# A residual by accumulated transposes, split weight folds, keys normed on GpSimd, and new engine orders in a pre-norm attention and FFN block

**Trace summary.** How to read it: one execution, slowest core, us unless ns; L and a number is a source line. 1 busy time by engine, 2 the same in 40 slices (tenths; PEclk the granted TensorE clock), 3 DMA queues, 4 the chain that set the end, 5 groups by cost and what they waited for, 6 DMA issues and landing times.

```text
span 86.4 us, 2431 instructions
## 1 busy us (share of the span) xinstructions
PE 76.8 (89%) x791; PEld 64.5 (75%) x791; DVE 74.3 (86%) x255; ACT 72.3 (84%) x253; POOL 55.4 (64%) x108
## 2 busy tenths in 40 slices
PE   4999978999999999999989999999999999977300
PEld 1357635959797998899979999898888888856200
DVE  4369999999999999899895998998979887999970
ACT  5284799999999999998995999767799878799940
POOL 5879686098980837359998898987866994030000
PEclk9999999999999999999999999999999985555555
DMA  0988967930899949400493000070070299949984
GB/s 6 286 249 268 379 238 222 404 106 11 93 141 124 131 50 145 56 0 0 54 145 44 0 8 0 1 124 0 11 119 2 42 175 181 191 117 196 337 313 163
DMA packets 9793, 11.09 MB, mean 128 GB/s; under 512 B 947, under 2 KB 6454, under 8 KB 9782
## 3 DMA queue, kind: packets, MB, share of 16 engines
q0 software_dynamic: 5312, 4.20, 36.3%
q1 hardware_dynamic: 4032, 6.49, 21.9%
q10 hardware_dynamic: 438, 0.26, 1.0%
HBM read 4.66 MB, written 2.10 MB: 78 GB/s over the span
## 4 chain that ended last, share of the span: by engine, by line
ACT 41%; PE 29%; POOL 16%; issue 5%; DVE 4%; DVEq 1%; ACTq 0%; POOLq 0%
ACT norm_sb L697 8%; PE bank L1418 7%; POOL r L445 6%; PE bank L1267 6%; ACT rise_by L678 6%; PE bank L1399 6%; ACT exp_k L596 5%; POOL r L461 5%; ACT k_sb L600 4%; ACT exp_q L592 4%; ACT norm_sb L578 4%; ACT hT L588 3%; PE bank L1431 3%; ACT norm_sb L628 3%; POOL xb_sb L429 2%
## 5 line engine op out<-in xcount | busy, mean ns | idle before, releaser
L697 ACT ACTIVATE norm_sb<-xb_sb,shift,gain 128x128 f32<-128x128 f32 x32 | 13.2, 481 | 0.1
L1376 PE MATMUL bank<-M_sb,qT 128*128 128x128 f32 x64 | 12.5, 277 | 0.0
L1377 PE MATMUL bank<-back,hT 128*128 128x128 f32 x64 | 12.4, 275 | 0.0
L483 POOL DMA_DIRECT2D x_sb<-xb_sb x8 | 7.7, 1298 | 4.7 <-ACT x_sb L652 4.7
L1418 PE MATMUL bank<-ones,reach 128*16 128x1 bf16 x256 | 9.9, 164 | 0.3
L955 DVE SCALAR_TENSOR_TENSOR xb_sb<-bank,r,xb_sb 128x128 f32<-128x128 f32 x32 | 9.0, 342 | 1.3 <-issue 1.3
L652 ACT ACTIVATE x_sb<-bank,r 128x128 f32<-128x128 f32 x32 | 9.6, 369 | 0.2
L1376 PEld LDWEIGHTS bank<-M_sb,qT 128*128 128x128 f32 x64 | 9.7, 192 | 0.0
L628 ACT ACTIVATE norm_sb<-bank 128x128 f32<-128x128 f32 x32 | 8.5, 287 | 1.5 <-PE bank L1377 1.3
L1377 PEld LDWEIGHTS bank<-back,hT 128*128 128x128 f32 x64 | 9.7, 192 | 0.0
L1399 PE MATMUL bank<-wz_c,hT 128*128 128x129 f32 x64 | 9.7, 286 | 0.0
(11 more groups left out here) (151 smaller groups left out, 214.3 us busy)
## 6 DMA issues: line engine op xcount, KB each, us to landing
xb_sb<-in_L_attn_x_dram SPq DMA_DIRECT2D x4, 512.0 KB, 5.0
xb_sb<-beta_sb POOLq DMA_DIRECT2D x4, 512.0 KB, 6.5
x_sb<-xb_sb POOLq DMA_DIRECT2D x8, 256.0 KB, 4.7
x_sb<-in_L_attn_x_dram SPq DMA_DIRECT2D x7, 256.0 KB, 5.8
out_dram<-x_sb SPq DMA_DIRECT2D x7, 256.0 KB, 2.1
x_sb<-in_L_attn_x_dram SPq DMA_DIRECT2D x2, 128.0 KB, 2.7
out_dram<-x_sb SPq DMA_DIRECT2D x1, 128.0 KB, 1.9
out_dram<-x_sb ACTq DMA_DIRECT2D x1, 128.0 KB, 1.9
```

Of the source, the lines that this page charges most:

```text
L697: last = nc.scalar.activation(norm_sb[:, t], xb_sb[:, t], ACT.Identity, bias=shift3[:, t:t + 1], scale=gain3[:, t:t + 1])
L1376: nc.tensor.matmul(o, qT[:, u, t * P:(t + 1) * P], M_sb[:, b], start=True, stop=False)
L1377: last = nc.tensor.matmul(o, hT[:, u, t * P:(t + 1) * P], back[:], start=False, stop=True)
```

**Old kernel.**

- time, median of 3 runs: 88.5 us (88.17 to 88.67)
- span of the profiled execution: 86.4 us
- TensorE busy: 76.8 us (89%)
- VectorE busy: 74.3 us (86%)
- ScalarE busy: 72.3 us (84%)
- GpSimd busy: 55.4 us (64%)
- granted TensorE clock, mean: 0.909
- chain that ended last: ScalarE 41%, TensorE 29%, GpSimd 16%, issue 5%, VectorE 4%

**Task.**

```python
def attn(x):                      # 16 heads of depth 8, linear attention
    q = elu(x @ Wq + bq) + 1
    k = elu(x @ Wk + bk) + 1
    k = k / sqrt(sum(k * k, per head) + 1e-6)
    a = (q @ k.T) @ (x @ Wv + bv)          # per head, no softmax
    y = x + a @ Wo + bo
    return layernorm(y, eps=1e-6) * gamma + beta

def ffn(x):
    s = x @ w_router                       # one score per row
    top = top_k(s, 768 of 1024)            # per batch
    return x.at[top].set(gelu(x[top] @ w_block))

x = x + attn(layernorm(x))
x = x + ffn(layernorm(x))
```

**Modification.** The residual h enters y by a transpose of hT that is accumulated in PSUM ahead of the product with M. The centred bo is worked out on VectorE from a mask `centre` and added, with 1, to every copy of hT; the added part is taken out again by the folded weights of q and k (`off_lift`) and, for the 1, by a -1 in the squares and in the gamma step. Wk and Wq are folded apart, each with its own transfer, and Wv is loaded last. GpSimd norms the keys of six halves in place of four. The GELU table is loaded by an instruction of its own. The warm-up has 8 products in place of 11, and the order of the calls is new on every engine.

```diff
-    KEYS_BY = "PDPDPDPD"
+    KEYS_BY = "PPPPPDPD"
-    BUSY = 11
+    BUSY = 8
 # GpSimd
             def first_masks():
                 nc.gpsimd.memset(minus_half[:], -0.5)
...
+                nc.gpsimd.tensor_scalar(centre[:], ident[:], 1.0, -1.0 / D, ALU.mult, ALU.add).then_inc(centre_set, 1)
+                nc.gpsimd.memset(mean[:], 1.0 / D).then_inc(mean_set, 1)
+            rank_counts()
             first_masks()
-            rank_counts()
...
+            head_masks()
             add_beta(0)
             norm_keys(0)
-            head_masks()
+            norm_keys(1)
             add_beta(2)
+            add_beta(3)
+            add_beta(1)
             norm_keys(2)
-            add_beta(1)
+            norm_keys(3)
             norm_keys(4)
             roots2(0)
             roots2(1)
             roots3(0)
-            add_beta(3)
+            norm_keys(6)
             roots2(2)
             roots3(1)
-            norm_keys(6)
             roots2(3)
 # ScalarE
-            act.dma_start(w_sb[:, 0:P], wq).then_inc(qk_in, 16)
-            act.dma_start(w_sb[:, P:2 * P], wk).then_inc(qk_in, 16)
+            act.dma_start(w_sb[:, P:2 * P], wk).then_inc(wk_in, 16)
+            act.dma_start(bo_all[:], bo.partition_broadcast(P)).then_inc(bo_in, 16)
             act.wait_ge(bias_zero, 1)
-            for n, vec in enumerate((bq, bk, bv)):
-                act.dma_start(bias_rows[0:1, n * P:(n + 1) * P], vec.unsqueeze(0)).then_inc(bias_in, 16)
+            act.dma_start(bias_rows[0:1, P:2 * P], bk.unsqueeze(0)).then_inc(bk_in, 16)
+            act.dma_start(w_sb[:, 0:P], wq).then_inc(wq_in, 16)
+            act.dma_start(bias_rows[0:1, 0:P], bq.unsqueeze(0)).then_inc(bq_in, 16)
+            act.dma_start(bias_rows[0:1, 2 * P:3 * P], bv.unsqueeze(0)).then_inc(bv_in, 16)
...
-            def copy_back():
-                act.wait_ge(back_full, 1)
-                nc.scalar.copy(back[:], bank_of(("rp", 0))[:, 0:P]).then_inc(back_set, 1)
...
             def copy_hT(u):
                 act.wait_ge(h_full, u)
-                nc.scalar.copy(hT[:, u], bank_of(("h", u))).then_inc(hT_done, 1)
+                nc.scalar.activation(hT[:, u], bank_of(("h", u)), ACT.Identity, bias=lift[:, 0:1]).then_inc(hT_done, 1)
...
+            def gelu_table():
+                nc.scalar.preload_act_table_set("gelu_apprx_tanh_and_others")
 # VectorE
+            def lift_by_bo():
+                dve.wait_ge(centre_set, 1)
+                dve.wait_ge(bo_in, 16)
+                nc.vector.scalar_tensor_tensor(out=bo_terms[:], in0=bo_all[:], scalar=1.0, in1=centre[:], op0=ALU.mult,
+                                               op1=ALU.mult, accum_out=bo_c[:, 0:1]).then_inc(bo_centred, 1)
+                dve.wait_ge(bo_centred, 1)
+                nc.vector.scalar_tensor_tensor(out=off_lift[:], in0=bo_c[:, 0:1].to_broadcast([P, P]), scalar=-1.0 / D,
+                                               in1=centre[:], op0=ALU.mult, op1=ALU.add).then_inc(off_lift_set, 1)
+                nc.vector.tensor_scalar(lift[:], bo_c[:], 1.0, None, ALU.add).then_inc(lift_set, 1)
...
             def y_gamma(u):
...
-                nc.vector.tensor_tensor(tiles(bank_of(("y", u))), tiles(bank_of(("y", u))),
-                                        gamma_sb[:].unsqueeze(1).to_broadcast([P, TH, D]), ALU.mult).then_inc(yg_done, 1)
+                nc.vector.scalar_tensor_tensor(out=tiles(bank_of(("y", u))), in0=tiles(bank_of(("y", u))), scalar=-1.0,
+                                               in1=gamma_sb[:].unsqueeze(1).to_broadcast([P, TH, D]), op0=ALU.add,
+                                               op1=ALU.mult).then_inc(yg_done, 1)
 # TensorE
+            def fold_q():
+                pe.wait_ge(mean_set, 1)
+                pe.wait_ge(dve_const, 1)
+                pe.wait_ge(bq_in, 16)
+                o = take(("wq", 0))[:, 0:P]
+                nc.tensor.matmul(o, mean[:], bias_rows[:, 0:P], start=True, stop=False)
+                pe.wait_ge(wq_in, 16)
+                pe.wait_ge(off_lift_set, 1)
+                nc.tensor.matmul(o, off_lift[:], w_sb[:, 0:P], start=False, stop=True).then_inc(wq_full, 1)
...
             def y_half(u):
...
-                    nc.tensor.matmul(o, qT[:, u, t * P:(t + 1) * P], M_sb[:, b], start=True, stop=False)
-                    last = nc.tensor.matmul(o, hT[:, u, t * P:(t + 1) * P], back[:], start=False, stop=True)
+                    nc.tensor.matmul(o, hT[:, u, t * P:(t + 1) * P], ident[:], is_transpose=True, start=True, stop=False)
+                    last = nc.tensor.matmul(o, qT[:, u, t * P:(t + 1) * P], M_sb[:, b], start=False, stop=True)
                 last.then_inc(y_full, 1)
...
             busy_start()
-            fold_qk()
+            fold_q()
+            fold_k()
             first_transpose(0)
             first_transpose(1)
-            fold_v()
+            q_proj(0)
+            transpose_h(1)
             first_keys(0)
             first_keys(1)
```

More of the change, by code:

```diff
@@ L115, in preln_linear_attention_mod_ffn @@
         centre = sb("centre", [P, P])
-        off_last = sb("off_last", [P, P])
-        off_bo = sb("off_bo", [P, P])
+        off_first = sb("off_first", [P, P])
+        off_lift = sb("off_lift", [P, P])
+        mean = sb("mean", [P, P])
+        bo_all, bo_terms = sb("bo_all", [P, P]), sb("bo_terms", [P, P])
+        lift, bo_c = sb("lift", [P, 1]), sb("bo_c", [P, 1])
         last_row = sb("last_row", [P, P])
@@ L281, in sum3_set @@
         def sum3_set(u):
-            by = [v for v in late if SUM_BY[v] == SUM_BY[u]]
-            return sum3_dve if SUM_BY[u] == "D" else sum3_act, by.index(u) + 1 if SUM_BY[u] == "D" else 2 * by.index(u) + 2
+            n = [v for v in late if SUM_BY[v] == SUM_BY[u]].index(u) + 1
+            return {"A": (sum3_act, 2 * n), "D": (sum3_dve, n), "P": (sum3_pool, n)}[SUM_BY[u]]
         def of_set(s):
@@ L477, in gains3, with norm_sum @@
                 nc.gpsimd.tensor_scalar(gain3[:, t0:t1], r3[:, t0:t1], 1.0, 1.0, ALU.mult, ALU.add).then_inc(gain3_done, 1)
+            def norm_sum(u):
+                a = TH * u
+                pool.wait_ge(shift3_done, group_of(SUM_GROUPS, u))
+                pool.wait_ge(gain3_done, group_of(SUM_GROUPS, u))
+                link(nc.gpsimd.tensor_tensor(norm_sb[:, a:a + TH, 0:D], xb_sb[:, a:a + TH],
+                                             gain3[:, a:a + TH].unsqueeze(2).to_broadcast([P, TH, D]), ALU.mult))
+                nc.gpsimd.tensor_tensor(norm_sb[:, a:a + TH, 0:D], norm_sb[:, a:a + TH, 0:D],
+                                        shift3[:, a:a + TH].unsqueeze(2).to_broadcast([P, TH, D]),
+                                        ALU.add).then_inc(sum3_pool, 1)
             def gelu_sum(u):
@@ L539, in _ @@
             shifts3(4)
+            gelu_sum(5)
+            gelu_sum(0)
+            gelu_sum(2)
             gelu_sum(4)
+            gelu_sum(1)
             gelu_sum(6)
-            gains3(2)
-            gelu_sum(5)
             gains3(3)
             gains3(4)
-            gelu_sum(1)
+            gelu_sum(7)
             gelu_sum(3)
-            gelu_sum(7)
         @block.scalar
@@ L577, in normalise1 @@
                 for t in range(TH * u, TH * u + TH):
-                    last = nc.scalar.activation(norm_sb[:, t, 0:D - 1], x_sb[:, t, 0:D - 1], ACT.Identity,
+                    last = nc.scalar.activation(norm_sb[:, t, 0:D], x_sb[:, t], ACT.Identity,
                                                 bias=shift1[:, t:t + 1], scale=r1[:, t:t + 1])
@@ L583, in first_copy @@
                 act.wait_ge(first_h_full, h + 1)
-                nc.scalar.copy(hT[:, 0, 2 * P * h:2 * P * h + 2 * P], bank_of(("hf", h))[:, 0:2 * P]).then_inc(first_hT, 1)
+                if h == 0:
+                    act.wait_ge(lift_set, 1)
+                nc.scalar.activation(hT[:, 0, 2 * P * h:2 * P * h + 2 * P], bank_of(("hf", h))[:, 0:2 * P], ACT.Identity,
+                                     bias=lift[:, 0:1]).then_inc(first_hT, 1)
             def copy_hT(u):
                 act.wait_ge(h_full, u)
-                nc.scalar.copy(hT[:, u], bank_of(("h", u))).then_inc(hT_done, 1)
+                nc.scalar.activation(hT[:, u], bank_of(("h", u)), ACT.Identity, bias=lift[:, 0:1]).then_inc(hT_done, 1)
             def exp_q_half(u):
@@ L627, in y_stats @@
                     n = TH * u + t
-                    last = nc.scalar.activation(norm_sb[:, n], bank_of(("y", u))[:, t * P:(t + 1) * P], ACT.Square,
-                                                accum_out=y_sq[:, n:n + 1])
+                    last = nc.scalar.activation(norm_sb[:, n, 0:D], bank_of(("y", u))[:, t * P:(t + 1) * P], ACT.Square,
+                                                bias=-1.0, accum_out=y_sq[:, n:n + 1])
                 last.then_inc(y_squares_done, 1)
@@ L634, in normal3 @@
                 for t in range(TH * u, TH * u + TH):
```

(323 more changed lines are left out.)

244 lines of the change are left out of this document (96 added, 148 removed), and 19 rows, old and new, of the table BANK_USES.

**Predicted.** From 15 to 36 us TensorE and ScalarE are full, to 53 us mostly GpSimd bounds, the last 12 us ScalarE. 88.5 - 0.4 - 1.0 + 0.2 = 87.3, less 0.2 for fewer stalls: 87.1 us, range 84.9 to 89.0.

**Effect.** Change in run time: +4.6%.

The kernel after took 92.61 us (median of 4 runs, 92.06 to 92.93) against 88.59 us (88.17 to 88.70) for the kernel before: a ratio of 1.0456 (95% interval 1.0413 to 1.0499), 4.0 us slower. The span of the profiled execution is 90.5 us against 86.4 us.

The account below looks back on a forecast made before the run.

Parts of the forecast that it names:

- The start was charged 0.2 us: Start of the kernel: the separate folds wait for more transfers, charged as a loss of 0.2 us.
- A way to a slower kernel: Start and first roots: waiting folds delay first keys 1 us, key halves delay roots 1.2 us; slower, chance 0.21.
- The tail was taken as unchanged: Last stretch: ScalarE loses one small copy, gains one, and its final sums stay; no gain in the tail.
- The cheaper y half: y tiles on TensorE: transposes replace second products, saving 0.44 us per half, 3.5 us in all; 0.4 us counted.
- The two additional key halves on GpSimd: Mostly before 36 us: two key halves leave VectorE, which loses 1.4 us of work; GpSimd gains 2.5 us.
- The gain of about 1 us on the roots: GpSimd chain: the last batch's add of beta, 1.55 us, is issued before the roots; 1.0 us counted as gain.

**Why the prediction was wrong.**

The main cause of the 4.0 us is the start: TensorE ran at half its clock from 9.0 to 15.8 us. With 16 warm-up products in place of 8, and nothing else changed, the kernel after took 90.0 us in place of 92.6, so 2.6 of the 4.0 us are due to the clock.

- **The start was charged 0.2 us.** This is the step that failed. It was priced as a few waits for transfers, and the cut of the warm-up from 11 to 8 products was listed and not priced at all. The broadcast of bo went onto ScalarE's queue ahead of Wq, and Wq needed 5.7 us to land against 2.7 before (2.8 us in the run with Wq right behind Wk and bo on another queue). The shorter warm-up ended at 4.84 us, TensorE then idled 2.4 us, and the granted clock fell to 0.50 just as the first products came: eight key products took 1.91 us and the first q projection 2.07 us, against 1.06 and 1.12 us in the run with 16 warm-up products. The first product on the transposed rows began 2.3 us later than before. Whether the shorter warm-up or the later loads alone would have lost the clock wasn't separated: no run had 11 products with the loads as they are. The Trainium skill, "TensorE: Matmul & The Clock Gate", Part 1, says that the clock follows how busy the array has been recently; the trace agrees, with 0.52 from 9 to 16 us behind that idle time, and 1.00 in the run with 16 warm-up products, which lasted to 7.4 us.
- **A way to a slower kernel was named, but too small.** The prediction said that the folding of the weights would wait for the bias and the queued transfers, which would delay the first keys by 1 us. These waits came, but the clock was not in the account. In the run with the clock kept, the first keys still began 3.5 us later than before (11.5 against 8.0 us): 2.1 us of that is the later first product on the transposed rows, 1.4 us the q projection and the transposes that the new order puts in between. How much of the time the late transfers themselves cost wasn't measured: the run that moved the loads only exchanged the wait for Wq for a wait of 1.8 us for the centred bias.
- **The tail was taken as unchanged.** The prediction looked at ScalarE's final sums and not at GpSimd's accumulating GELU sums, of which the change put all eight behind the last root (six stood there before) and the sum of half 3 last. The fourth merge needs it and waited 2.05 us. With the sums in the order of the merges and nothing else changed the kernel took 91.97 us, 0.6 us less but not clear of the spread; on top of the 16 warm-up products the same edit took it from 90.0 to 89.2 us, which is.
- **The cheaper y half came as forecast**, four transposes of 0.11 us in place of four products of 0.22 us. How much of it reached the end, which was forecast at 0.4 us, wasn't measured: no run put the second product back.
- **The two additional key halves on GpSimd did no harm that shows.** The prediction's way to a slower kernel counted on them too, for 1.2 us on the first roots. GpSimd was idle 4.5 us, waiting for ScalarE's squares, just before its second group of roots, so it had room for them; no run moved them back.
- **The gain of about 1 us on the roots seems to be there, and more.** With the clock and the order of the sums repaired, the last root starts at the same 65.5 us as before although the first y statistics start 3.4 us later, and ScalarE's last sum starts 1.2 us earlier. How much of the 3.4 us is the add of beta, and how much the two GELU sums that no longer stand among the roots, wasn't separated. It comes back at the end: the burst of sums and the stores share the DMA engines, the last store takes 3.5 us in place of 1.9, and the kernel takes 89.2 us, no less than before. That this burst is the rest of the loss is read from the trace; no run spread the sums out with the clock steady.

**What to carry to other kernels.**

Here the clock was kept by a warm-up that lasted until the first real product could run, and lost by one that ended 2.4 us before it. So when a change moves loads, puts a transfer onto the queue of the first weights or cuts the warm-up, look at the granted clock of the first 20 us, and at how long the first products take, before pricing anything behind it. Where each engine runs a fixed list, as here, a delay at the start can be carried to the end whole (2.0 us at the first y statistics and at the last root, 2.6 us in the time). Issue accumulating transfers in the order in which their readers come (0.8 us here), and look at what they may take from the stores that follow.

**What the runs showed of the hardware.**

- An idle stretch of 2.4 us after 3.6 us of warm-up was followed by a granted clock of 0.50 for 6.8 us, although TensorE was busy for 6.4 of the 7 us from 9 to 16. With 11 products the clock stayed at 1.00 through the start in one profiled run, which had a wait of 1.8 us before the folds, and fell for 3.4 us in another, which had no wait over 0.6 us: the length of the wait alone didn't settle it.
- The clock row can show 1.00 where TensorE is slow. It stands at 1.00 during the warm-up, though the products took 0.63 us each and only the last four of sixteen 0.38 us; and with GELU sums 0 and 2 among the roots it stood at 1.00 while key products took 421 ns in place of 275.
- Transposes accumulated in PSUM with float32 products took 0.11 us each in the chain, and the clock stayed at 1.00 through all eight y halves of the kernel after.
- ScalarE's copy of 128 x 512 out of PSUM took 585 ns in the kernel before; in the kernel after, as an Identity with a bias for each partition, 687 ns.
